# Three-relation edge counts beside the 34-relation means: a bounded second pass, a moved store, another order on VectorE

## What was changed

The store of the counts moves from SyncE, where it stood between the loads of units, to ScalarE's queue behind the 32nd unit. The repeated pass is asked for with a count of at least 2; a flag (`again`, set if a key holds more than 512 edges) decides whether it covers all 17 column groups and 15 key pairs or one of each, and it stores only the pairs it covers. ScalarE copies the counts of a unit's two keys between its last weight roundings, not behind them. SyncE asks for the node types and embedding rows ahead of the first unit's list and weights. VectorE makes the first unit's `pick` and splits its rows and weights ahead of `positions`, and computes the embedding columns right behind `positions`, not at the end.

```diff
...
-        passes = sb("passes", [1, 1], I32)
+        passes = sb("passes", [1, 3], I32)
+        again = sb("again", [1, 1], F32)
         slot_src2 = sb("slot_src2", [SLOT, tiles2], F16)
         slot_dst2 = sb("slot_dst2", [SLOT, tiles2], F32)
         cnt_flat = sb("cnt", [NP, keys * HALF], U16)
...
         def pass_number(p):
             return nc.s_assert_within(p, 1, passes_max - 1, skip_runtime_bounds_check_because="passes_max bounds their number")
 
+        def column_group(n):
+            return nc.s_assert_within(n, 0, list_units - 1, skip_runtime_bounds_check_because="list_units bounds their number")
+
+        def pair_number(k):
+            return nc.s_assert_within(k, 0, key_units - 1, skip_runtime_bounds_check_because="key_units bounds their number")
+
         def count_passes(eng):
-            return eng.value_load(passes[0:1, 0:1], min_val=1, max_val=passes_max)
+            return eng.value_load(passes[0:1, 0:1], min_val=2, max_val=passes_max)
+
+        def columns_again(eng):
+            return eng.value_load(passes[0:1, 1:2], min_val=1, max_val=list_units)
+
+        def pairs_again(eng):
+            return eng.value_load(passes[0:1, 2:3], min_val=1, max_val=key_units)
 
         def has_third(eng, u):
             return eng.value_load(plan[0:1, 1, bass.ds(u, 1)], min_val=0, max_val=1)
...
 
             for i, a in enumerate((second.src, second.dst, second.etype)):
                 sp.dma_start(raw[:, i, :], a.rearrange("(p c) -> p c", p=EP)).then_inc(edges_loaded, 16)
-            load(0, True)
             with nc.allow_non_contiguous_dma(reason="five node types per partition"):
                 sp.dma_start(type_i[:], second.node_types.rearrange("(k p) -> p k", p=NP)).then_inc(types_loaded, 16)
             sp.dma_start(emb_rows[:], second.emb.unsqueeze(0).broadcast_to([NP, emb_count, emb_dim])).then_inc(types_loaded, 16)
-            def store_counts():
-                sp.dma_start(second.adj.rearrange("(t k) p c -> p (t k) c", t=second.kinds),
-                             cnt.rearrange("p (t a) c -> p t (a c)", a=2)).then_inc(adj_stored, 16)
-
-            def load_units(first, end):
-                with sp.Fori(first, end) as u:
-                    load(nc.s_assert_within(u, 1, units - 1, skip_runtime_bounds_check_because="as above"), False)
-
+            load(0, True)
             end = count(sp)
-            split = w_rel.shape[0]
-            load_units(1, split)
-            sp.wait_ge(key_copied, keys + 1)
-            store_counts()
-            load_units(split, end + 1)
-            sp.wait_ge(adj_stored, 16)
+            with sp.Fori(1, end + 1) as u:
+                load(nc.s_assert_within(u, 1, units - 1, skip_runtime_bounds_check_because="as above"), False)
             with sp.Fori(1, count_passes(sp)) as n:
                 p = pass_number(n)
-                sp.wait_ge(key_copied, keys * p + keys + 1)
-                store_counts()
-                sp.wait_ge(adj_stored, 16 * p + 16)
+                pairs = pairs_again(sp)
+                with sp.Fori(0, pairs) as m:
+                    k = pair_number(m)
+                    sp.wait_ge(key_copied, keys * p + 2 * k + 3)
+                    sp.dma_start(second.adj[bass.ds(k, 1), :, :].rearrange("a p c -> p (a c)"),
+                                 cnt[:, bass.ds(2 * k, 2), :].rearrange("p a c -> p (a c)")).then_inc(adj_stored, 16)
+                sp.wait_ge(adj_stored, 16 * key_units * p - 16 * key_units + 16 * pairs + 16)
                 sp.sem_inc(waited, 1)
             sp.wait_ge(w_loaded[fc - 1], 16 * end + 16)
             sp.sem_inc(waited, 1)
...
 
                     act.wait_ge(w_used, fc * u + f + 1)
                     split_w(u + 1, f)
-                if key_pair is not None:
-                    for b in range(2):
-                        copy_key(key_number(2 * key_pair + b))
+                    if f >= fc - 3 and key_pair is not None:
+                        copy_key(key_number(2 * key_pair + f - (fc - 3)))
 
                 def take_y(tiles):
                     act.wait_ge(w_used, fc * u + fc)
...
                 one_unit(unit(n))
             with act.Fori(0, key_units) as n:
                 one_unit(unit(n + list_units), n)
+            act.wait_ge(key_copied, keys + 1)
+            nc.scalar.dma_start(second.adj.rearrange("(t k) p c -> p (t k) c", t=second.kinds),
+                                cnt.rearrange("p (t a) c -> p t (a c)", a=2)).then_inc(adj_stored, 16)
             with act.Fori(list_units + key_units, count(act)) as n:
                 one_unit(unit(n))
 
...
 
                 dve.wait_ge(summed, 1)
                 then(v.tensor_reduce(most[:], ps_b[0:1, 256 + keys:256 + 2 * keys], AX_X, ALU.max))
-                then(v.tensor_scalar(passes[:], most[:], 1.0 / room, (room - 1) / (2 * room), ALU.mult, ALU.add))
-                then(v.tensor_scalar(passes[:], passes[:], 1, None, ALU.max))
+                then(v.tensor_scalar(passes[:, 0:1], most[:], 1.0 / room, (room - 1) / (2 * room), ALU.mult, ALU.add))
+                then(v.tensor_scalar(passes[:, 0:1], passes[:, 0:1], 2, None, ALU.max))
+                then(v.tensor_scalar(again[:], most[:], float(room), None, ALU.is_gt))
+                then(v.tensor_scalar(passes[:, 1:2], again[:], float(list_units - 1), 1.0, ALU.mult, ALU.add))
+                then(v.tensor_scalar(passes[:, 2:3], again[:], float(key_units - 1), 1.0, ALU.mult, ALU.add))
                 then(v.tensor_scalar(before[:], ps_b[0:EP, 256:256 + keys], 1.0, None, ALU.subtract))
                 then(v.tensor_tensor(before[:, 1:keys], before[:, 1:keys], ends[:, 0:keys - 1], ALU.subtract))
                 for k in range(keys):
...
                 then(v.scalar_tensor_tensor(over[:], key[:], float(LOTS), over[:], ALU.mult, ALU.add))
                 then(v.tensor_tensor(hi[:], hi[:], over[:], ALU.add))
 
+            def embeddings():
+                dve.wait_ge(types_loaded, 32)
+                then(v.tensor_copy(type_f[:], type_i[:]))
+                for t in range(emb_count):
+                    ins = v.tensor_scalar(is_type[:, t, :], type_f[:], float(t), None, ALU.is_equal)
+                then(ins)
+                for t in range(emb_count):
+                    for k in range(NT):
+                        to = second.h[:, k, width:width + emb_dim]
+                        if t == 0:
+                            ins = v.tensor_scalar(to, emb_rows[:, t, :], is_type[:, t, k:k + 1], None, ALU.mult)
+                        else:
+                            ins = v.scalar_tensor_tensor(to, emb_rows[:, t, :], is_type[:, t, k:k + 1], to, ALU.mult, ALU.add)
+                    then(ins)
+
             def columns(n, before=0):
                 dve.wait_ge(columns_used, n + before + 1)
                 at = bass.ds(COLUMNS * n, COLUMNS)
...
                     split_w(u + 1, f)
 
             v.engine_nop().then_inc(g_ready, 2)
-            positions()
             make_pick(0)
             for j in range(UNIT):
                 split_e(0, j)
             for f in range(fc - 1):
                 split_w(0, f)
+            positions()
+            embeddings()
             with dve.Fori(0, list_units) as n:
                 one_unit(unit(n), lambda: columns(n))
             take_lists(0)
...
             dve.wait_ge(key_copied, keys + 1)
             with dve.Fori(1, count_passes(dve)) as n:
                 p = pass_number(n)
-                dve.wait_ge(adj_stored, 16 * p)
+                dve.wait_ge(adj_stored, 16 * key_units * p - 16 * key_units + 16)
                 done = [0]
 
                 def then_again(ins):
...
                 tiles_of_edges(then_again)
                 assert done[0] == PASS_STEPS
                 dve.sem_inc(waited, 1)
-                with dve.Fori(0, list_units) as n:
-                    columns(n, list_units * p)
+                with dve.Fori(0, columns_again(dve)) as n:
+                    columns(column_group(n), list_units * p)
                 take_lists(p)
-                with dve.Fori(0, key_units) as n:
+                pairs = pairs_again(dve)
+                with dve.Fori(0, pairs) as n:
                     for b in range(2):
                         k = key_number(2 * n + b)
                         key_onehots(k, b, keys * p)
                         dve.wait_ge(key_counted, keys * p + k + 3)
                         at = cnt[:, bass.ds(k, 1), :].rearrange("p a c -> p (a c)")
                         v.tensor_tensor(at, at, ps_b[0:NP, 0:HALF], ALU.add).then_inc(key_copied, 1)
-
-            dve.wait_ge(types_loaded, 32)
-            then(v.tensor_copy(type_f[:], type_i[:]))
-            for t in range(emb_count):
-                ins = v.tensor_scalar(is_type[:, t, :], type_f[:], float(t), None, ALU.is_equal)
-            then(ins)
-            for t in range(emb_count):
-                for k in range(NT):
-                    to = second.h[:, k, width:width + emb_dim]
```

(13 more changed lines are left out.)

## The computation

```python
# edges: 5000 random pairs, both ways, and a loop for each node; sorted by dst
edge_type_34 = randint((10625,), 0, 34);  edge_type_3 = randint((10625,), 0, 3)
# block 0
seg  = edge_type_34 * n + dst
agg  = segment_sum(h[src], seg);  cnt = segment_sum(ones, seg)
mean = agg / maximum(cnt, 1)
h1   = einsum('rni,rio->no', mean, W_rel) + h @ W_root + b      # W_rel: 34 x 768 x 768
# block 2, three times
h    = relu(segment_sum of (h @ w_rel[edge_type_3])[src] / count[dst, edge_type_3], by dst, + h @ w_root + b)
```

## Baseline

| | |
|---|---|
| median of three runs | 2109.06 us |
| profiled execution, its own time | 2108.71 us |
| its span in the profile | 2107.0 us |
| TensorE matmuls, busy | 1732.3 us (82%) |
| VectorE busy | 1239.7 us (59%) |
| ScalarE busy | 625.6 us (30%) |
| GpSimd busy | 370.0 us (18%) |
| mean granted TensorE clock | 0.90 of 2.4 GHz |
| counts stored (`adj<-l_means_cnt`) | 2 issues of 2307.1 KB |

### One profiled run, no edit

How to read it: one execution, slowest core, us unless ns; L and a number is a source line. 1 busy time by engine, 2 the same in 40 slices (tenths; PEclk the granted TensorE clock), 3 DMA queues, 4 the chain that set the end, 5 groups by cost and what they waited for, 6 DMA issues and landing times. The chain is left out here.

```text
span 2107.0 us, 31131 instructions
## 1 busy us (share of the span) xinstructions
PE 1732.3 (82%) x10275; PEld 1582.0 (75%) x10276; DVE 1239.7 (59%) x2229; ACT 625.6 (30%) x839; POOL 370.0 (18%) x302
## 2 busy tenths in 40 slices
PE   2865199999989999994233399899999999999988
PEld 1744199899878888883121399789998999999988
DVE  7879777676765667545645364724454443444463
ACT  3000155565644555542000322212222211222221
POOL 6020255554533434321000000000000000000000
PEclk9885599999999999996555699899999999999999
DMA  4000289797967787764000311122221211222211
GB/s 143 28 10 1 83 243 257 220 261 219 266 197 210 204 240 209 227 164 107 0 0 15 119 53 53 53 58 77 76 65 43 64 51 45 60 63 65 63 49 52
DMA packets 86370, 232.45 MB, mean 110 GB/s; under 512 B 10355, under 2 KB 24521, under 8 KB 86314
## 3 DMA queue, kind: packets, MB, share of 16 engines
q1 hardware_dynamic: 66970, 160.50, 23.8%
q0 software_dynamic: 19344, 71.18, 14.5%
HBM read 190.01 MB, written 41.64 MB: 110 GB/s over the span
## 5 line engine op out<-in xcount | busy, mean ns | idle before, releaser
L923 PE MATMUL layers_ps_o<-layers_w_hi,layers_g_hi 128*125 128x384 f32 (+1 forms) x1040 | 362.4, 348 | 4.4 <-DVE layers_w_lo L787 3.2
L924 PE MATMUL layers_ps_o<-layers_w_lo,layers_g_hi 128*125 128x384 f32 (+1 forms) x1040 | 360.9, 347 | 0.0
L925 PE MATMUL layers_ps_o<-layers_w_hi,layers_g_lo 128*125 128x384 f32 (+1 forms) x1040 | 360.6, 347 | 0.0
L948 PE MATMUL layers_ps_g<-a,h_hi 125*128 125x316 f32 x840 | 197.5, 317 | 54.2 <-DVE h_lo L409 41.3
L1897 PE MATMUL l_means_ps<-l_means_w_hi,l_means_g_hi 128*128 128x512 f32 (+1 forms) x912 | 237.3, 341 | 0.0
L1583 ACT CAST l_means_w_hi<-l_means_w_raw 128x768 fp32r<-128x768 f32 x209 | 174.8, 839 | 204.8 <-PE l_means_ps L1897 183.6
L1897 PE MATMUL l_means_ps<-l_means_w_hi,l_means_g_lo 128*128 128x512 f32 (+1 forms) x912 | 235.0, 339 | 0.0
L1897 PE MATMUL l_means_ps<-l_means_w_lo,l_means_g_hi 128*128 128x512 f32 (+1 forms) x912 | 234.2, 338 | 0.0
L1744 DVE TENSOR_TENSOR l_means_w_lo<-l_means_w_raw,l_means_w_hi 128x768 fp32r<-128x768 f32 x209 | 190.8, 946 | 61.2 <-ACT l_means_w_hi L1583 53.0
L923 PEld LDWEIGHTS layers_ps_o<-layers_w_hi,layers_g_hi 128*125 128x125 f32 x1040 | 194.2, 187 | 14.4 <-issue 4.5
L925 PEld LDWEIGHTS layers_ps_o<-layers_w_hi,layers_g_lo 128*125 128x125 f32 x1040 | 193.9, 186 | 5.5
(11 more groups left out here) (318 smaller groups left out, 2582.3 us busy)
## 6 DMA issues: line engine op xcount, KB each, us to landing
l_means_w_raw<-in_L_gnn_W_rel SPq DMA_DIRECT2D x210, 384.0 KB
layers_w_raw<-in_L_gnn_w_rel SPq DMA_DIRECT2D x39, 384.0 KB, 3.5
layers_w_raw<-in_L_gnn_w_rel SPq DMA_DIRECT2D x21, 448.0 KB, 3.8
layers_a_raw<-adj SPq DMA_DIRECT2D x9, 769.0 KB
layers_w_raw<-in_L_gnn_W SPq DMA_DIRECT2D x18, 384.0 KB, 4.8
l_means_list_now<-targets SPq DMA_DIRECT2D x35, 192.0 KB
layers_w_raw<-in_L_gnn_w_root SPq DMA_DIRECT2D x13, 384.0 KB, 3.7
adj<-l_means_cnt SPq DMA_DIRECT2D x2, 2307.1 KB
```

The lines of the kernel that those rows point to most:

```text
L923: t.matmul(out, g_hi[:, f, rows], w_hi[:, f, cols], start=(f == 0), stop=False)
L924: t.matmul(out, g_hi[:, f, rows], w_lo[:, f, cols], start=False, stop=False)
L925: mm = t.matmul(out, g_lo[:, f, rows], w_hi[:, f, cols], start=False, stop=(f == fc - 1))
L948: mm = t.matmul(ps_g[:, buf, at:at + PART[p]], rows[:, k, f * 128:(f + 1) * 128], a[:, k, cols], start=(k == 0 and part == 0), stop=(k == ...
```

## On the chip

The changed kernel takes 1914.49 us (median of four runs, 1912.50 to 1916.60) against 2109.16 us before. The profiled execution took 1916.6 us, its span is 1914.9 us.

What follows compares the result with a forecast made beforehand. It took the units' start, their middle and above all the stretch behind the last unit to set the time. Terms -162 - 4 - 9 - 18 + 14 = -179 gave 1930 us; it predicted 1931 us, range 1917 to 1947.

Steps and rivals of the forecast that it cites:

- The pass: Behind the last unit: the repeated pass shrinks to one column group and one key pair, 67 + 95 = 162 us less.
- what ends the block: End of the block: the embedding steps leave it, some 4 us less; no term for the second store of the counts.
- The key copies: Middle of the units: TensorE's wait for the first key's copy, 18.7 us over 15 units, ends; 18 us less.
- The first store's queue: End of the units: the 13.65 us wait for the last list, behind the count store, mostly goes, say 9 us.
- The start: Start of the units: positions and embeddings, about 33 us, precede the first split of sums, at 276 to 282 us; 14 us lost.
- the slower case: Flag on, whole pass stays, start and store's contention cost more than key waits give: about 2118 us; chance 0.02.
- the store's contention: Contention of the count store with the weights: the rest of the 13.65 us wait, beyond the 9 us expected to go.

## Looking back

### Why the prediction was right in its main cause and missed its range

The kernel went from 2109.2 to 1914.5 us. The main cause is the repeated counting pass behind the last unit. It ran in full, on VectorE and TensorE in turn with the other engines done, although no key of this graph overflows; the change cuts it to one of 17 column groups and one of 15 key pairs. With this cut alone in the kernel before, the time was 1950.0 us, 158.5 us less. Between the traces that stretch fell from 176.9 to 17.2 us. The rest, 36 us, is the sum of smaller terms, one of which is a loss; taken back one at a time in the changed kernel, the small second store, the moved key copies, the first store on ScalarE's queue and the order on VectorE are worth 17.6, 21.3, 6.9 and -8.3 us, some 37 us together.

- **The pass.** Forecast -162 us, by the length of its groups (4.2 us) and pairs (6.8 us). It was -159.7 us. VectorE idles 1.9 us ahead of the short pass's group and 1.2 us ahead of its pair with nothing to wait for in the trace, where it idled 0.5 us each before. It may be the reading of the two new loop bounds; that is not shown. That the loop's body runs once at a count of 1 was an assumption; with the count written as 1 in the kernel before, the trace still showed one pass. Its own formula gives 1 as well, as long as no key holds over 512 edges.
- **The step that failed: what ends the block.** The forecast took VectorE's embedding steps for the last thing before the engines meet, booked their move as -4 us, and put the wait for the second store of the counts at nothing. In the kernel before, the embedding steps did not set the time. The last thing was this store of the whole counts, 2307 KB from SyncE, issued at 1151.0 us; SyncE waited 22.8 us for it to land, and the next block's first load followed at 1175.6 us, 24.6 us after the issue, while VectorE had finished at 1160.2 us. In the changed kernel the store is one pair of keys, 154 KB, SyncE waits 2.3 us for it, and VectorE's last step at 981.8 us ends the block: the load follows 5.8 us behind the store's issue. That is -18.8 us where -4 stood. With the whole store put back in the changed kernel the time was 1932.1 us, 17.6 more. And with the short pass alone in the kernel before, the embedding steps still at the end, VectorE was done 15 us before the next block began, so they cost nothing there. The profile of the kernel before had the hint, 2 issues of 2307.1 KB, and the smaller store stands in the diff.
- **The key copies.** Forecast -18 us, from TensorE's wait for ScalarE's copy of each unit's first key count (18.7 us in 15 units). The stretch of the units became 19.2 us shorter, and with the copies put back behind the weight roundings the kernel took 1935.8 us, 21.3 more than the changed one. Cause and size were right; the 2 to 3 us between the figures are within what such a stretch and such a comparison scatter.
- **The first store's queue.** Forecast -9 us, from VectorE's wait of 13.65 us for the last list, put down to the count store ahead of it in SyncE's queue. The end of the units became 7.4 us shorter, and with the store back in that queue the time was 1921.4 us, 6.9 more, with the same wait of 13.65 us in its trace. The cause was right; about half of the wait was worth something. VectorE now waits 3.75 us for the store itself, and its work on that list takes 10.9 us where it took 7.9, as ScalarE's roundings then wait for TensorE's last unit. What the forecast and the change both overlooked: this last list, and the rows and weights split behind it, belong to no unit. Each unit prepares the next, and so does the last. In the kernel before, TensorE began its last product at 963.2 us, and VectorE's selection from that list began at 966.2; nothing uses it, nor what VectorE does from there to 974.1 us. The changed kernel does the same from 945.1 to 956.0 us. Without this work the list would hold nobody up; no run left it out.
- **The start.** Forecast +14 us, as VectorE now holds the first unit's sums back by the whole of positions and embeddings. The first split of sums moved from 265.3 to 277.5 us; 1.2 us of that were lost earlier, where the code is the same, so it was +11.0. Two parts make up most of it. The embedding steps, 4.4 us, now stand ahead of the first split. And VectorE, which before began with the edges at 228.4 us, now idles until the list lands at 236.4; the 29 us of positions became 27. With places and embeddings ahead of the splits again the kernel took 1906.2 us, 8.3 less than the changed one. So the new order on VectorE makes the kernel slower, by 6 us in the traces and 8 in the medians; the total hides that. Whether the embeddings would now be better at the end was not run: there VectorE finishes only 1.0 us ahead of the next block, so their 4.4 us would no longer be hidden.

With -19 for -4 the forecast's sum is 1915 us. That it then meets the measured time to a microsecond is luck: the other terms missed by 1 to 3 us each, and their misses nearly cancel. Three slips in its figures changed nothing: its terms add up to 1930 us where it named 1931; 354 edges for a key is already the mean with the loops, not a figure to add 40 to; and for the slower case, a key with over 512 edges and so the whole pass, its own terms without the pass give 2092 us, not 2118, unless the start and the store's contention cost 26 us more than it had priced.

On the store the Trainium skill bears directly. In "DMA: Bandwidth & Descriptors", section "Why a DMA increments its semaphore by 16 and not by 1", it says that such a transfer uses the largest number of engines up to 16 that divides the slowest dimension of both sides. Worked out from that rule, as an estimate, 125 partitions use 5 engines. The traces agree: with the store alone in flight the engines were 3 tenths busy (5 of 16 is 0.31), while it moved at 107 to 113 GB/s.

### What to carry to other kernels

Follow the last step of a block beyond the engine that looks busiest: a store that must land before the engines meet can hide everything that runs beside it, and then only its own length counts. A loop meant for rare data should be bounded in its body as well as in its count, if the body runs once even at the count that was meant to skip it. In a loop where each step prepares the next, look at what the last step prepares. A change in several parts is judged part by part: here 195 us were won with one part that loses 6 to 8.

### What the runs showed of the hardware

- A loop from 1 to a count read from memory, meant to run count - 1 times, ran its body once when the count was 1: in the kernel before with the short pass and the count written as 1, one pass stands in the trace at 976 us. It also ran once with the count at 2, in the changed kernel. In the kernel before the needless pass cost 177 us plus the wait for a second store.
- The whole count store, 125 partitions, took 24.6 us until SyncE went on, at about 110 GB/s. In the kernel before, with loads, gathers and additions in flight together, single stretches of 1.9 us between 900 and 975 us reached 400 GB/s. A layout that spreads the store over more engines was not tried.
- A list load issued 4 us behind that store in the same queue took 22.4 to 23.0 us to issue, where 0.34 us is usual. Issued from ScalarE's queue the store took 0.59 us to issue and held up neither the list nor the weights.
- TensorE's granted clock was 0.50 of full speed (1.2 GHz) through the whole pass before, from 974 to 1151 us, with TensorE busy for 59 of 177 us (row below: stretch, length, busy us of PE, PEld, DVE, ACT and POOL with their instructions, granted clock, DMA share, GB/s). What the low clock cost within the pass no run separates. Behind the pass it explains none of the gain: both kernels start the next block at 0.50, and from there they take 931.4 and 932.1 us.

```profile
974.00:1151.00 177.00, 59.15 (x206) 33.45 (x206) 101.27 (x380) 0.00 (x0) 3.12 (x2) 0.50 0.03 5
```
